# Fourteen row scatters ahead of a recurrence instead of eight, and one wait fewer

### What does this kernel compute?

```python
def reference(x, Wq, Wv, Wg, Wo, beta, ln_g, ln_b, router, w_in, w_out, bias):
    # x: 8 x 512 x 256 f32; 16 heads; 8 experts, top 2, hidden 512
    xn = layernorm(x)
    q, v = xn @ Wq, xn @ Wv
    # recurrence over the 512 positions of each sequence
    states[t] = sigmoid(beta) * states[t - 1] + v[t]
    s = (layernorm(q * states) * ln_g + ln_b) * silu(xn @ Wg) @ Wo
    logits = xn @ router.T
    gates = softmax(top2(logits))
    moe = sum over a token's two experts e of
          gate * ((silu(a) * b) @ w_out[e].T),  a, b = split(xn @ w_in[e].T)
    return x + s * silu(moe + bias)
```

### Which lines change?

The wait of GpSimd for the choice of both halves is taken out ahead of the scatters, and the count of scatters ahead of the first step goes from 8 to 14. The wait for `routed` inside `scatter` stays: the first scatter of each half waits until that half has its slots. The number of scatters behind each step's `rstd` (8) stays, and so does their total (64), so that the last group shrinks.

```diff
-SCATTERS_FIRST = 8
+SCATTERS_FIRST = 14
 SCATTERS_EACH = 8
...
-            pool.wait_ge(chosen_ready, GROUPS)
             done = SCATTERS_FIRST
             scatter(0, done)
             for c in range(CH):
                 if c >= 1:
                     pool.wait_ge(z_ready, c)
                 rstd(0, y_var, c + 1, y_rstd)
                 end = min(done + SCATTERS_EACH, N_SCATTERS)
                 scatter(done, end)
                 done = end
```

### Where does the old version spend its time?

The page is one execution under the profiler, slowest core; times in us unless marked ns, Lnnn a source line. Parts: engine busy times, 40 slices in busy tenths (PEclk is TensorE's granted clock), DMA queues, the critical chain, the costliest instruction groups (busy, mean ns, idle before and its releaser), DMA issues.

```text
span 522.1 us, 12299 instructions
## 1 busy us (share of the span) xinstructions
PE 431.0 (83%) x3574; PEld 340.9 (65%) x3575; DVE 305.4 (58%) x587; ACT 215.1 (41%) x340; POOL 275.8 (53%) x524
## 2 busy tenths in 40 slices
PE   1866885988795899999899999999999999998000
PEld 1753442655463698888788888888888888765000
DVE  4898799898753535454445444544545454444067
ACT  4874263787542733333233323342424333232050
POOL 4712775788776125656465655464656556543200
PEclk9999897999998899999999999999999999999655
DMA  8800266986953124665434333443434333442498
GB/s 258 305 5 22 85 229 222 312 296 215 336 199 101 43 83 64 146 154 93 71 50 71 52 55 65 71 54 67 60 62 61 64 58 60 66 62 30 74 337 303
DMA packets 52693, 64.71 MB, mean 124 GB/s; under 512 B 5552, under 2 KB 47536, under 8 KB 52656
## 3 DMA queue, kind: packets, MB, share of 16 engines
q1 hardware_dynamic: 37712, 45.55, 28.4%
q0 software_dynamic: 13296, 17.83, 20.3%
q10 hardware_dynamic: 1664, 1.06, 0.7%
HBM read 40.02 MB, written 28.74 MB: 132 GB/s over the span
## 4 chain that ended last, share of the span: by engine, by line
PE 45%; DMA 14%; DVE 13%; issue 13%; POOL 11%; SPq 2%; ACT 1%; DVEq 0%; POOLq 0%
PE bankC L1068 14%; PE bankB L1068 14%; PE bankA L1068 13%; DMA y_dram<-rows_raw 8%; POOL slots_dram L452 6%; PE bankD L1192 3%; DMA rows_raw<-slots_dram 2%; DMA w_raw<-x_in 2%; POOL stat L416 2%; DVE w_raw L919 1%; DVE w_raw L1046 1%; DVE work L910 1%; DMA w_raw<-y_dram 1%; DVE bn L736 1%; DVE work L923 1%
## 5 line engine op out<-in xcount | busy, mean ns | idle before, releaser
L526 POOL DMA_INDIRECT y_dram<-rows_raw x71 | 113.3, 1596 | 31.6 <-issue 31.6
L1068 PE MATMUL bankC<-w_raw,rows_raw 128*128 x852 | 99.6, 273 | 2.2 <-DVE rows_raw L1038 2.2
L452 POOL DMA_INDIRECT slots_dram<-rows_raw,pos_i x64 | 73.8, 1153 | 38.1 <-issue 19.9
L1068 PEld LDWEIGHTS bankC<-w_raw,rows_raw 128*128 128x128 f16 x852 | 82.0, 98 | 14.1 <-issue 3.1
L1068 PE MATMUL bankA<-rows_raw,w_raw 128*128 128x256 f16 x768 | 90.0, 274 | 0.1
L1068 PE MATMUL bankB<-rows_raw,w_raw 128*128 128x256 f16 x768 | 89.1, 273 | 0.0
L1068 PEld LDWEIGHTS bankA<-rows_raw,w_raw 128*128 x768 | 75.5, 98 | 9.6 <-issue 0.5
L1068 PEld LDWEIGHTS bankB<-rows_raw,w_raw 128*128 x768 | 75.2, 98 | 8.3
L985 DVE TENSOR_TENSOR rows_raw<-rows_raw 128x512 f16<-128x512 f32 x64 | 44.3, 693 | 45.6 <-ACT rows_raw L674 45.6
L981 DVE SCALAR_TENSOR_TENSOR rows_raw<-rows_raw,bankA 128x512 f32<-128x512 f32 x32 | 22.0, 687 | 73.7 <-ACT rows_raw L669 73.7
L674 ACT ACTIVATE rows_raw<-rows_raw 128x512 f16<-128x512 f32 x64 | 40.3, 630 | 49.6 <-DVE rows_raw L981 48.8
(11 more groups left out here) (181 smaller groups left out, 650.3 us busy)
## 6 DMA issues: line engine op xcount, KB each, us to landing
work<-w_exp_in SPq DMA_DIRECT2D x24, 512.0 KB
rows_raw<-slots_dram SPq DMA_DIRECT2D x32, 260.0 KB
w_raw<-x_in SPq DMA_DIRECT2D x9, 512.0 KB, 4.3
y_dram<-bias_in SPq DMA_DIRECT2D x4, 1024.0 KB
w_raw<-y_dram SPq DMA_DIRECT2D x8, 512.0 KB, 7.5
out<-w_raw SPq DMA_DIRECT2D x8, 512.0 KB, 3.7
work<-x_in SPq DMA_DIRECT2D x7, 512.0 KB
slots_dram<-fill SPq DMA_DIRECT2D x9, 260.0 KB
```

The lines of the kernel that those rows point to most:

```text
L452: pool.indirect_dma_start(out=slots_dram, out_offset=bass.IndirectOffsetOnAxis(slot, 0), in_=row, in_offset=None, bounds_check=SLOTS - 1, ...
L526: pool.indirect_dma_start(out=y_dram, out_offset=bass.IndirectOffsetOnAxis(to, 0), in_=ys[i][:, s, :], in_offset=None, bounds_check=ROWS_O ...
L1068: last = pe.matmul(out_ap, lhsT, rhs, start=(n == 0), stop=(n == len(todo) - 1))
```

### How long did it take before?

| | |
|---|---|
| time, median of 3 runs | 524.33 us (523.84 to 525.78) |
| the profiled execution's own time | 523.84 us |
| its span, first to last instruction | 522.1 us |
| mean granted TensorE clock | 0.947 |
| busy: TensorE matmul (PE) | 431.0 us (83%) |
| busy: VectorE (DVE) | 305.4 us (58%) |
| busy: GpSimd (POOL) | 275.8 us (53%) |
| busy: ScalarE (ACT) | 215.1 us (41%) |
| the 64 row scatters (L452) on GpSimd | 73.8 us busy, 1153 ns of one, 38.1 us idle before them |

### What happened to the run time?

Change in run time: +1.4%.

The changed kernel takes 532.21 us (median of 4, 531.54 to 532.52) against 524.42 us of the kernel before: 7.8 us more, ratio 1.0143 with a 95% interval of 1.0119 to 1.0166. The profiled execution took 531.88 us, with a span of 530.1 us (522.1 before).

A forecast was written before the change was run, and what follows sets the result against it. GpSimd's scatters were taken to set the pace in steps 3 to 7, and TensorE to be 97% busy behind the first hidden matmul. That matmul's 5.8 us gain gave 524.3 - 5.8 = 518.5 us, range 516.3 to 521.4.

The forecast's parts named there:

- The step that failed: Start of the recurrence: fourteen scatters take 18 us, end near 57.4 us, so the first normalization at 58.36 isn't delayed.
- The other side: Scatters beside VectorE's choice of experts (42 to 47 us) slow both; first steps 4 us late, rows by 168, time 526 us.
- The chance of 0.03 for slower: Whole kernel: chance given to slower by over 0.5%, against 0.84 for faster by over 0.5% and 0.13 for within.
- The six scatters taken ahead: Last group, behind step 6's normalization: two scatters left of eight, the last starting near 154.5 us instead of 162.70.
- The first hidden matmul of the experts: Start of the experts on TensorE: starts near 165.7 us instead of 171.49, 5.8 us sooner.
- The transposes of the first slots: End of the recurrence: TensorE goes straight on at 163.3 us instead of idling 5.45 us for the slot rows.
- The steps in between: Recurrence steps between first and last group: eight scatters each are kept, so their pace stays.

### Why was the prediction wrong?

**Main cause.** The change lets GpSimd's scatters start at 40.22 us instead of 47.94, beside TensorE's last logits matmuls, and while such scatters are issued, these matmuls hardly get done. VectorE can start the second choice (of the experts of the tokens' second half) at 60.50 us instead of 42.70, and the steps of the recurrence behind it are 16 us late. With the wait out as well but 8 scatters instead of 14 ahead of the first step, the choice starts at 52.09 us and the kernel takes 533.35 us. With 14 scatters that start only behind the last logits (43.85 us), it starts at 42.90 us, and the kernel takes 520.83 us against 525.82 of the kernel before in the same runs. The stall of the logits thus comes from that overlap, and it lasts until 1.4 to 2.4 us after the last of these scatters.

**The step that failed** is that the first normalization of the recurrence, which stood at 58.36 us, isn't delayed. The prediction put this term at nothing because it summed GpSimd's own time alone (14 scatters of 1.29 us, ended near 57.4; measured 58.09), and was right in that. But it took TensorE's and VectorE's times of before as given, as if an earlier scatter met nobody. The normalization came at 75.72 us, 17.4 us late, as VectorE waited for TensorE's logits. The wait that was removed had kept the scatters off the logits matmuls, whatever it was put there for.

**The other side was named, with the wrong partner and a fourth of the size.** It spoke of scatters that slow VectorE's choice, and so delay the first steps by 4 us. The choice is not hurt: from its first reduction to the start of the scan behind it, it takes 46.86 - 42.90 = 4.0 us with scatters beside it, as 46.66 - 42.70 without. TensorE is: 32 matmuls of 8 columns that took 0.95 us were issued over 7.5 us, and signalled 10.1 us after the group ahead of them. The chance of 0.03 for slower was far too small for a change that creates an overlap the trace of before doesn't contain.

**What held.** The six scatters taken ahead are missing in the last group, which holds two instead of eight, and that was worth a little more than forecast. The first hidden matmul of the experts was to come 5.8 us sooner. Between the normalization of step 6 and that matmul the changed kernel makes up 15.9 - 8.8 = 7.0 us; with the wait put back and 14 scatters it is 9.1 - 2.5 = 6.6 us. The transposes of the first slots follow the recurrence without a wait, as forecast. The steps in between kept their eight scatters and their pace: 14.6 us from one to the next between steps 2 and 6, 14.7 in the kernel before.

**What the cause is not.** Not the number 14: with the wait put back and 14 scatters the kernel took 525.83 us, as the kernel before (525.82). Not bytes: six additional scatters with 32 bytes a row instead of 1,040 moved the choice to 49.36 us, and the kernel took 528.68 us. Not the loading of program code that stands in this stretch: in that same kernel it started at 50.01 us, behind the start of the choice. Not row transfers out of SBUF: the same rows moved by SyncE's queue at 110 to 162 GB/s left the choice at 43.84 us and the kernel at 524.58 us. The Trainium skill, page "SBUF — State Buffer", section "A bandwidth-pool intuition that's wrong (but worth ruling out)", says that TensorE reads and DMA out of SBUF run together at full speed; these transfers agree, as 96 logits matmuls took 2.55 us beside them. Not a busy GpSimd: seven powers computed from 39.73 to 47.3 us left the choice at 43.70 us and the kernel at 525.2 us. What is left is what a scatter of GpSimd has beside these three: the making and starting of its row descriptors, and destinations spread by a list. These two weren't separated, and which part of the chip TensorE and a scatter share wasn't shown.

**Also open** is what kind of TensorE work is held. Scatters beside TensorE aren't enough: in the kernel before, from 92 to 164 us, GpSimd issued some 40 of them, and TensorE went through some 400 matmuls, busy for 64.3 of the 72 us. Nor is it a matter of narrow matmuls alone. In the faster kernel, with scatters from 43.85 to 61.7 us, the first step's projections, 512 columns wide, passed; but the second step's, issued from 54.01 to 56.8 us, reached VectorE only at 63.89. Nor does a held matmul always stay held until the scatters end. In the kernel with the wait put back, with scatters from 48.72 to 68.1 us, the same projection, issued up to 57.5 us, reached VectorE at 60.29, in the midst of them.

### What carries over to other kernels?

Before a wait is removed or work is started earlier, list what then runs beside it that didn't before, on every engine, and give that overlap a price and a chance, even if the two share neither data nor bandwidth. Try scatters issued by GpSimd outside a stretch where another engine waits for many short matmuls; here 3.6 us of later start turned a loss of 7.8 us into a gain of 5.0. And where a wait ends with "remote", compare the signals with the rows: an issued matmul isn't a finished one.

### What did the runs show of the hardware that was not expected?

- While GpSimd issued scatters, TensorE issued its last 8-column matmuls in handfuls, at first of four or five and 0.74 us apart, 32 of them over 7.5 us; without scatters 32 took 0.95 us.
- A matmul's signal came up to 10 us after its row (50.44 and 60.48 us), here once the scatters were over; a 512-column projection under scatters was signalled 2.8 us after its rows' end (57.5 and 60.26 us), while they went on.
- A scatter of 128 rows took GpSimd 0.97 us, with 32 bytes a row as with 1,040 (1.26 us for the very first).
- The clock fell with the stall: it was granted at 0.50 (1.2 GHz) from 48 to 60 us and 0.58 on average from 60 to 72 us, against 0.86 and 1.00 in the kernel before, after TensorE had worked only in handfuls. What that alone cost wasn't separated.
